# Quarter transfers moved to GpSimd's queue, a first quarter in four parts, and distances per group in a two-layer image kernel

## What was changed

- SyncE now issues only the loads of the first quarter (in four parts of one group each, 768 KB), the group loads and the constants sels in this stage. GpSimd issues the other quarter loads, all stores of normalised parts and quarters, the base stores, and the loads of the next image. Three one-element additions (tick) stand behind GpSimd's waits.
- The first quarter is loaded, normalised and stored in four parts; a group waits for its own part.
- GpSimd no longer normalises the last quarter; VectorE does all four. The order on VectorE is quarter 3 at group 2, quarter 2 at group 3, bases at groups 0, 1, 4, 5, statistics of the next image at groups 7, 8, 10, 12 and 13 (before: 9, 10, 12, 14, 15).
- Own squares, column sums (TensorE) and distances are made for each group inside the loop, with two alternating small buffers and PSUM banks 6 and 7.
- In the fold, the loads of images n+2 and n+3 wait for the first product of image n; before, the first of them waited for nothing and the others for the last product of image n-1.
- Semaphores of the moved transfers are no longer cleared per image; their waits count on with the image number b.

```diff
-        gi = arena[0:NW, 3072:3072 + GN].rearrange("p (g m) -> p g m", g=MG)
-        gt = arena[0:NW, 4224:4224 + GN].rearrange("p (g m) -> p g m", g=MG)
-        gif = arena[0:NW, 3072:3072 + GN]
+        gi = arena[0:NW, 40728:40872].rearrange("p (s m) -> p s m", s=2)
+        gt = arena[0:NW, 40872:40944]
...
-                def load_x1_quarter(i):
-                    sp.dma_start(xs[i].rearrange("p (r a) c -> p r (a c)", a=2),
-                                 pairs(x1d, 16 * i, 16)).then_inc(S[f"xs{i}"], 16)
-                load_x1_quarter(0)
-                load_x1_quarter(3)
-                load_x1_quarter(1)
-                sp.dma_start(sels, cst_d[:, lay["sel"][0]:lay["sel"][0] + 21 * NW]).then_inc(S["sels_loaded"], 16)
-                def quarter(i):
-                    return xs[i].rearrange("p (r a) c -> p r (a c)", a=2)
-                def store_quarter(i):
-                    if i < 3:
-                        sp.wait_ge(S["gn_ready"], 2 + i)
-                    else:
-                        sp.wait_ge(S["quarter_ready"], 1)
-                    sp.dma_start(pairs(xnd[PAD:PAD + IMG], 16 * i, 16), quarter(i)).then_inc(S[f"xn_stored{i}"], 16)
-                def store_base(i):
-                    sp.wait_ge(S[f"base_ready{i}"], 1)
-                    sp.dma_start(pairs(x1d, 16 * i, 16), quarter(i)).then_inc(S[f"base_stored{i}"], 16)
+                def x1_part(j):
+                    return xs[0].rearrange("p (r a) c -> p r (a c)", a=2)[:, 4 * j:4 * j + 4, :]
+                for j in range(4):
+                    sp.dma_start(x1_part(j), pairs(x1d, 4 * j, 4)).then_inc(S[f"x1_loaded{j}"], 16)
                 planes = xnd[PAD:PAD + IMG].rearrange("(y h w) -> h y w", y=H, w=C)
-                store_quarter(0)
                 sp.wait_ge(S["fk_padded"], 2)
                 for g in range(MG):
-                    if g % 4 == 0:
-                        sp.wait_ge(S[f"xn_stored{g // 4}"], 16)
+                    if g < 4:
+                        sp.wait_ge(S[f"part_stored{g}"], b * 16 + 16)
+                    elif g % 4 == 0:
+                        sp.wait_ge(S[f"xn_stored{g // 4}"], b * 16 + 16)
                     if g >= 2:
                         sp.wait_ge(S["r_done"], g - 1)
...
                         sp.dma_start(fk[g % 2][0:HM, 8 * ki:8 * ki + 8, 2:2 + C],
                                      planes[ki:ki + HM, 8 * g:8 * g + 8, :]).then_inc(S[f"fk_loaded{g % 2}"], 16)
                     if g == 1:
-                        store_quarter(1)
-                    if g == 2:
-                        store_quarter(3)
-                        store_base(0)
-                    if g == 3:
-                        sp.wait_ge(S["base_stored0"], 16)
-                        load_x1_quarter(2)
-                    if g == 4:
-                        store_base(1)
-                    if g == 6:
-                        store_quarter(2)
-                    if g == 7:
-                        store_base(3)
-                    if g == 8:
-                        store_base(2)
-                        sp.wait_ge(S["base_stored1"], 16)
-                        load_quarter(xnext, 0, next_loaded)
-                    if g == 9:
-                        sp.wait_ge(S["base_stored2"], 16)
-                        load_quarter(xnext, 1, next_loaded)
-                    if g in (11, 13):
-                        i = (11, 13).index(g)
-                        sp.wait_ge(S["next_read"], i + 1)
-                        load_quarter(xnext, 2 + i, next_loaded)
+                        sp.dma_start(sels, cst_d[:, lay["sel"][0]:lay["sel"][0] + 21 * NW]).then_inc(S["sels_loaded"], 16)
                 for i in range(4):
-                    sp.wait_ge(S[f"base_stored{i}"], 16)
+                    sp.wait_ge(S[f"base_stored{i}"], b * 16 + 16)
...
                     if n + 2 < NF:
-                        if n >= 2:
-                            sp.wait_ge(S["y_ready"], y_at(n - 1, 8))
+                        sp.wait_ge(S["y_ready"], y_at(n, 0))
                         load_image(n + 2)
...
-                pool.wait_ge(S["rows_ready"], 2)
-                pool.wait_ge(S["xs3"], 16)
-                pool.tensor_tensor(xs[3], xs[3], mr, ALU.subtract).then_inc(S["quarter_chain"], 1)
-                pool.wait_ge(S["quarter_chain"], 1)
-                pool.tensor_tensor(xs[3], xs[3], rr, ALU.mult).then_inc(S["quarter_ready"], 1)
+                def quarter(i):
+                    return xs[i].rearrange("p (r a) c -> p r (a c)", a=2)
+                def x1_quarter(i):
+                    pool.dma_start(quarter(i), pairs(x1d, 16 * i, 16)).then_inc(S[f"xs{i}"], 16)
+                def store_normed(i, made):
+                    pool.wait_ge(S["xn_ready"], made)
+                    pool.dma_start(pairs(xnd[PAD:PAD + IMG], 16 * i, 16), quarter(i)).then_inc(S[f"xn_stored{i}"], 16)
+                def store_base(i):
+                    pool.wait_ge(S[f"base_ready{i}"], 1)
+                    pool.dma_start(pairs(x1d, 16 * i, 16), quarter(i)).then_inc(S[f"base_stored{i}"], 16)
+                def next_quarter(i):
+                    pool.dma_start(xg[i % 2].rearrange("p (r a) c -> p r (a c)", a=2),
+                                   pairs(xnext, 16 * i, 16)).then_inc(next_loaded[i % 2], 16)
+                for j in range(4):
+                    pool.wait_ge(S["xn_ready"], j + 1)
+                    pool.dma_start(pairs(xnd[PAD:PAD + IMG], 4 * j, 4),
+                                   quarter(0)[:, 4 * j:4 * j + 4, :]).then_inc(S[f"part_stored{j}"], 16)
+                x1_quarter(1)
+                x1_quarter(3)
+                store_normed(1, 5)
+                store_base(0)
+                pool.wait_ge(S["base_stored0"], b * 16 + 16)
+                pool.tensor_tensor(tick[:, 1:2], tick[:, 0:1], tick[:, 0:1], ALU.add)
+                x1_quarter(2)
+                store_base(1)
+                pool.wait_ge(S["base_stored1"], b * 16 + 16)
+                pool.tensor_tensor(tick[:, 2:3], tick[:, 0:1], tick[:, 0:1], ALU.add)
+                next_quarter(0)
+                store_normed(3, 6)
+                store_normed(2, 7)
+                store_base(3)
+                store_base(2)
+                pool.wait_ge(S["base_stored2"], b * 16 + 16)
+                pool.tensor_tensor(tick[:, 3:4], tick[:, 0:1], tick[:, 0:1], ALU.add)
+                next_quarter(1)
+                for i in (2, 3):
+                    pool.wait_ge(S["next_read"], i - 1)
+                    next_quarter(i)
...
-                def normalise(i):
-                    dve.wait_ge(S[f"xs{i}"], 16)
-                    link(nc.vector.tensor_tensor(xs[i], xs[i], mr, ALU.subtract))
-                    nc.vector.tensor_tensor(xs[i], xs[i], rr, ALU.mult).then_inc(S["gn_ready"], 1)
+                def normalise(a, loaded, count):
+                    dve.wait_ge(loaded, count)
+                    link(nc.vector.tensor_tensor(a, a, mrow[:, 0:1, :].to_broadcast([128, a.shape[1], C]), ALU.subtract))
+                    nc.vector.tensor_tensor(a, a, rrow[:, 0:1, :].to_broadcast([128, a.shape[1], C]), ALU.mult).then_inc(S["xn_ready"], 1)
                 cr = crow[:, :, :].rearrange("p (x a) c -> p x (a c)", x=1).to_broadcast([128, 16, 2 * C])
                 def base(i):
-                    dve.wait_ge(S[f"xn_stored{i}"], 16)
+                    if i:
+                        dve.wait_ge(S[f"xn_stored{i}"], b * 16 + 16)
+                    else:
+                        for j in range(4):
+                            dve.wait_ge(S[f"part_stored{j}"], b * 16 + 16)
                     both = xs[i].rearrange("p (r a) c -> p r (a c)", a=2)
                     link(nc.vector.tensor_tensor(both, both, cr, ALU.mult))
                     nc.vector.tensor_tensor(xs[i], xs[i], mr, ALU.add).then_inc(S[f"base_ready{i}"], 1)
-                normalise(0)
-                normalise(1)
+                def own_squares(g):
+                    if g >= 2:
+                        dve.wait_ge(S["sq_done"], g - 1)
+                    nc.vector.tensor_tensor(gi[:, g % 2, :], gs[:, g, :], c_("i72", NW), ALU.mult).then_inc(S["gi_ready"], 1)
+                    dve.wait_ge(S["gi_ready"], g + 1)
+                    link(nc.vector.tensor_reduce(sqm[:, g:g + 1], gi[:, g % 2, :], AX, ALU.add))
+                def distances(g):
+                    dve.wait_ge(S["sq_done"], g + 1)
+                    link(nc.vector.tensor_scalar(gt, bank[6 + g % 2][0:NW, 0:NW], sqm[:, g:g + 1], None, ALU.add))
+                    link(nc.vector.scalar_tensor_tensor(gt, gs[:, g, :], -2.0, gt, ALU.mult, ALU.add))
+                    link(nc.vector.tensor_tensor(gt, gt, c_("bmask", NW), ALU.mult))
+                    nc.vector.tensor_reduce(d8[:, g, :], gt.rearrange("p (j c) -> p c j", j=9), AX, ALU.add).then_inc(S["d_ready"], 1)
+                    dve.wait_ge(S["d_ready"], g + 1)
+                for j in range(4):
```

(82 more changed lines are left out.)

## What the kernel has to compute

```python
motif = patches.reshape(B, G, 9, Cg, L)              # G = 16, Cg = 8, 3x3 shifted views
gram = jnp.einsum('bgjcl,bgjdl->bgjcd', motif, motif)
sq = jnp.einsum('bgjcl,bgjcl->bgjc', motif, motif)
d2 = sq[..., :, None] + sq[..., None, :] - 2.0 * gram
nn_idx = jnp.argmin(jnp.where(eye, jnp.inf, d2), axis=-1)
u_max = jnp.max(nn_idx, axis=-1)
c_max = jnp.sum(nn_idx == u_max[..., None], axis=-1)
motif_nn = jnp.take_along_axis(motif, u_max[..., None, None], axis=3)
term = jnp.floor(motif * motif_nn * c_max[..., None, None] / Cg)
out = fold(motif * batch_mask + term)                # the shifted views added back
x = x + out
```

## The kernel as it stood

| what | value |
|---|---|
| time, median of 3 runs | 17947.04 us (17943.02 to 17965.79) |
| the profiled execution's own time, and its span | 17945.4 us, 17943.6 us |
| busy: PE, DVE, ACT, POOL | 82%, 61%, 32%, 15% |
| chain that ended last: PE, DMA, DVE, issue | 58%, 16%, 14%, 7% |
| second image: first and last matmul of the distance stage's groups | 3479.8 us, end at about 3861.6 us |
| one group on PE without waits (L1303 and L1308, then L1289 and L1292) | 14.2 + 0.6, then 2.4 + 1.1 us |
| second image: end of the statistics chain ahead of the first normalising step (L979) | 3430.2 us |
| a 768 KB store to x_rows, issue to landing (median) | 4.3 us |
| GpSimd, one gather of 128 rows (L628); of 32 rows (L636) | 2.01 us; 0.85 us (shortest seen) |

### Profiler output for the unedited kernel

One profiled execution on the slowest core, in us unless ns is written; L12 is line 12 of the kernel. 1 busy time (PEld: TensorE's weight loads), 2 busy tenths in 40 slices (PEclk: granted clock), 3 DMA queues, 4 the chain that ended last, 5 costly groups with the idle time before them and its releaser, 6 DMA issues.

```text
span 17943.6 us, 190545 instructions
## 1 busy us (share of the span) xinstructions
PE 14678.2 (82%) x75288; PEld 9559.1 (53%) x75288; DVE 10989.0 (61%) x18019; ACT 5659.3 (32%) x8880; POOL 2746.0 (15%) x1749
## 2 busy tenths in 40 slices
PE   8877898778897788977889778897788977889778
PEld 3556445654456544565445654456544565445654
DVE  7544876448763487644866348663486634866348
ACT  3223332233332333323333223332233323333223
POOL 0011400114001140011300113001130011300113
PEclk9878998789987899878988789887898878988789
DMA  2255612556225562255621556215562155621656
GB/s 66 63 139 158 159 42 60 144 157 156 44 59 146 156 155 43 59 147 157 152 46 56 148 159 150 47 55 154 153 149 48 54 156 152 152 44 54 165 147 148
DMA packets 1196624, 2018.55 MB, mean 112 GB/s; under 512 B 43810, under 2 KB 1034402, under 8 KB 1195684
## 3 DMA queue, kind: packets, MB, share of 16 engines
q1 hardware_dynamic: 1115812, 1533.96, 32.6%
q0 software_dynamic: 79872, 471.93, 11.3%
HBM read 1502.39 MB, written 503.32 MB: 112 GB/s over the span
## 4 chain that ended last, share of the span: by engine, by line
PE 58%; DMA 16%; DVE 14%; issue 7%; SPq 2%; ACT 1%; POOL 1%; POOLq 0%; DVEq 0%; ACTq 0%
PE bank L1208 17%; DMA arena<-x_normed,idxr 11%; PE bank L1303 9%; PE bank L1229 6%; PE bank L1230 6%; PE bank L1261 5%; PE bank L1242 5%; DVE arena L1121 5%; DVE arena L1110 4%; DMA arena<-x_normed 2%; PE bank L1289 1%; SPq L483 1%; DVE arena L1135 1%; PE bank L1270 1%; PE bank L1272 1%
## 5 line engine op out<-in xcount | busy, mean ns | idle before, releaser
L1345 PE MATMUL bank<-arena,cst 128*128 128x380 f32 x9120 | 3354.9, 513 | 684.2 <-DVE arena L1121 683.6
L926 DVE SCALAR_TENSOR_TENSOR arena<-arena,dwt 128x512 f32<-128x512 f32 x5376 | 3593.9, 746 | 0.0
L1208 PE MATMUL bank<-arena,diag 128*128 128x512 f32 x6912 | 3061.0, 597 | 0.0
L1303 PE MATMUL bank<-arena 126*120 126x216 f32 x9728 | 1911.1, 358 | 1081.3 <-issue 656.6
L1345 PEld LDWEIGHTS bank<-arena,cst 128*128 128x128 f32 x9120 | 1775.1, 201 | 1864.5 <-DVE arena L1121 840.5
L822 ACT ACTIVATE arena<-arena 128x1520 f32<-128x1520 f32 (+2 forms) x1152 | 1670.7, 1452 | 3479.3 <-DVE arena L1110 3247.9
L1110 DVE SCALAR_TENSOR_TENSOR arena<-arena,small 128x1520 f32<-128x1520 f32 (+2 forms) x1152 | 2008.3, 1775 | 750.2 <-DMA arena<-x_normed,idxr 505.1
L1303 PEld LDWEIGHTS bank<-arena 126*120 126x120 f32 x9728 | 1833.4, 190 | 1132.3 <-issue 1089.8
L1208 PEld LDWEIGHTS bank<-arena,diag 128*128 128x128 f32 x6912 | 1279.5, 189 | 1775.5 <-issue 1775.5
L636 POOL DMA_INDIRECT arena<-x_normed,idxr x896 | 1578.2, 1761 | 2687.1 <-DVE arena L1110 2581.0
L1121 DVE SCALAR_TENSOR_TENSOR arena<-arena 128x1520 bf16<-128x1520 f32 (+2 forms) x1152 | 1932.4, 1712 | 14.5 <-ACT arena L822 12.1
(11 more groups left out here) (161 smaller groups left out, 12397.5 us busy)
## 6 DMA issues: line engine op xcount, KB each, us to landing
arena<-x_normed SPq DMA_DIRECT2D x384, 756.0 KB
arena<-in_x SPq DMA_DIRECT2D x36, 3072.0 KB, 16.5
v_pieces<-arena SPq DMA_DIRECT2D x128, 768.0 KB, 3.3
arena<-v_pieces SPq DMA_DIRECT2D x192, 512.0 KB, 20.2
arena<-in_x SPq DMA_DIRECT2D x128, 768.0 KB, 5.9
x_rows<-arena SPq DMA_DIRECT2D x128, 768.0 KB, 4.3
arena<-x_rows SPq DMA_DIRECT2D x32, 3072.0 KB, 18.0
x_normed<-arena SPq DMA_DIRECT2D x32, 3072.0 KB, 12.1
```

What stands on the lines that cost most here:

```text
L926: ins = nc.vector.scalar_tensor_tensor(a, tap(t, j), dwt[:, t, j:j + 1], a, ALU.mult, ALU.add)
L1208: last = mm(bank[6 + q % 2][:, :], diag[:, t - 6, j, :], pre[:, t, j // 3:j // 3 + 4, j % 3:j % 3 + 128], start=(j == 0), stop=(j == 8))
L1303: mm(bank[g % 2][0:120, 0:216], st[0:HM, w:w + WB, :], f[0:HM, :, w:w + WB + 4], start=(w == 0), stop=(w == WM - WB))
L1345: last = mm(dst, wgt, rows(src)[:, a:z, kj:kj + WM], start=False, stop=(k == 8), skip_group_check=True)
```

## Expected

TensorE was taken to bound the middle of the distance stage, with idle time from SyncE's single queue. The terms gave together 85 us an image, 680 us in all: 17270 us, 17040 to 17640 us 8 times in 10.

## Measured

New time over old: 0.9656, so faster.

The changed kernel takes 17327.86 us (median of 4 runs, 17323.37 to 17337.81), the kernel before 17945.03 us; the ratio is 0.9656, 95% interval 0.964 to 0.9673, so 617 us less. The profiled execution took 17331.43 us, its span is 17329.7 us.

What follows compares the result with a forecast made beforehand.

Steps and rivals of the forecast that it cites:

- start 18: Start of the distance stage: loading, normalising and storing the first quarter in 768 KB parts saves 18 us an image.
- middle 42: Middle of the distance stage: three TensorE gaps, 77 us together, from waiting in SyncE's queue; 42 us an image saved.
- end 22: End of the distance stage: DVE is on the path for 25.7 us, about 3 us remain; 22 us saved.
- first gathers of the fold 3: Fold: delaying its first loads gives the first gathers perhaps 3 us an image.
- left-over loads would be late by sharing the DMA engines: Middle of the distance stage: the bytes stay, so a group's load that meets a quarter is late by some 5 us.
- some of this is given back by sharing the DMA engines with the other parts: Start of the distance stage: sharing DMA engines with the other parts reduces the saving, counted as 18 us.
- The rival: GpSimd's descriptor writing, 25 us a quarter, only cancels the gain; at 30 us, 18550 us; chance of slower 0.10.

## Review

### Why the prediction held in total and not in its terms

The forecast was 17270 us (17040 to 17640) and the time is 17328 us. The sum of 85 us an image came out as about 76 us, but of the four terms (start 18, middle 42, end 22, first gathers of the fold 3) only two are right in size, one is off by a factor of six, one has the wrong sign, and the second largest contribution was not in it. Without that one, 22.1 us an image in the attention, the terms add up to 54 us: that the total came so close is luck.

**Main cause: SyncE's order, in the middle of the stage.** Before, one engine's program held the group loads and the large transfers with their waits; where a large transfer had to wait for its data, the next group load was issued 7 to 22 us late and then landed behind it, and TensorE stood 81.4 us an image. With the large transfers on GpSimd no load is issued late and it stands 27.3 us. The forecast said 42 us saved in the middle; it is 49.7, which over eight images is 398 of the 617 us. Two runs show that it is the order: in the kernel before, a base store moved from behind the loads of group 2 to behind those of group 4, with what hangs on it and the same queue and bytes, took the 23.0 us gap ahead of group 3 away and brought the time from 17960.0 to 17775.4 us; and the changed kernel with the quarters back on SyncE, in an order that suits their data, stood 3.0 us ahead of the groups, with a middle of 329.7 us in place of 335.8 and a time of 17171.6 us. There it stood another 20.6 us ahead of column sums, on a wait of VectorE, so that run shows that one queue can issue every load in time, and not that a single queue leaves TensorE no wait. That left-over loads would be late by sharing the DMA engines was also forecast: 27.3 us are left, where some 35 to 40 were counted, and in the largest gap left the DMA engines were busy all the time (share 1.02).

**End.** Forecast 22 us, measured 19.2. The mechanism held (distances inside the loop leave 3.3 us after the last combination, 22.5 before). The term was counted from the start of the last statistics at 3862.0; their first 3.1 us ran beside the last combination's matmuls and were not on the path. No run made this part alone; it is read from the two traces, and the kernels with the old end all show 32.3 us, those with the new one 13.1.

**Start.** Forecast 18 us, measured 3.0: the mis-sized term. The parts do what was said: normalising takes 3.5 us and the store 4.1, and up to the issue of the first group load some 22 us are won in the second image. But "some of this is given back by sharing the DMA engines with the other parts" named the wrong sharer and left it 3 to 5 us, where that load lost 20. GpSimd issues the loads of quarters 1 and 3 five microseconds after the load of group 0, and that load took 29.4 us in place of 9.4. Held back until the first two group loads had landed, these quarters let it land in 15.0 us, the start fell to 39.9 us (16.9 us under the kernel before, close to the forecast), and the time to 17253.6 us. The Trainium skill, page DMA: Bandwidth & Descriptors, section Queues, rings and completion order, says that each DMA engine takes turns between its queues and leaves one only after a whole packet. The trace agrees in that a load of the other queue, issued later, slowed one issued earlier; that the turns go by packets no run here shows.

**Fold.** Forecast 3 us faster, measured 17.7 us slower. The fold takes 16 slices of an image in pairs, and the change lets the loads of the next pair wait for the first product of this one. The term looked at the first gathers alone, and those did come sooner: the second tap of the first pair started 5.9 us earlier. By the end of that pair nothing is left of it (0.1 us, against the changed kernel with the old wait). In the later pairs the loads are issued some 5 us later than before, from 3.3 us ahead of the pair's first product to 1.8 us behind it; the fourth product then starts 3.6 to 5.3 us later in its pair, and each of the next six pairs loses 2 to 4.5 us. That the loads slow the gather for that product, which runs at the time, is read from this order. With the old wait put back the fold took 608.0 us in place of 631.8, and the kernel 17148.1 us: this one line costs 180 us of what the change won.

**What was missing: the place of the arena.** The attention's matmuls are 22.1 us an image faster, though no line of them changed. The change adds a tensor of 16 bytes, which moves every tensor behind it by 32 bytes, the arena (the large on-chip tensor that holds most data) from byte 59104 to 59136 of each partition; these addresses come from the allocation, no trace shows them. With that tensor alone, unused, the kernel before took 17732.4 in place of 17948.4 us: 216 us, over a third of the 617 us measured. It is 22.3 us an image in these matmuls and 5.0 us in the fold. The path: TensorE pauses for some microseconds every 128 matmuls there, with no wait of the program that the profile shows, while the loads of v run; rows of 512 bytes took the DMA engines 94.7 ns each before, 75.3 after and 74.9 with the padding alone, and the pauses shrank with them (429.7 us in 69 pauses, 253.6 in 66 and 252.0 in 68). Each of these pauses ends 1.3 to 2.1 us after a packet of 16384 bytes of the instruction queue has landed, and the stretch has one such packet for every 128 matmuls. So TensorE most likely waits there for its instructions; that the rows of v hold the packet back is argued from the times shrinking together, and no run takes the loads of v away.

**The rival.** The strongest way to a slower kernel was GpSimd's descriptor writing, at 12 ns a row worked out from gathers, 25 us a quarter. A quarter's issue took about 1.2 us. The price per row of a gather does not carry over to a plain transfer, and it was not a price to begin with: it set the longest gather of 128 rows (2.01 us, median 1.43) against the shortest of 32 rows (0.85 us, median 1.66).

Put together from the runs: padding -216 us, the fold's wait +180 us, the stage's 71.9 us an image -575 us, in all -611 of the 617 us measured.

### What to carry to other kernels

An engine that issues transfers works through one program, so a transfer that must wait for its data holds up every load behind it: put each transfer where its data is surely there, or give the waiting ones a queue of their own; then look at what now shares the DMA engines with the load that the next stage starts on, and hold the others back until it has landed. A moved wait decides which transfers run at the same time, also in a stage that nobody meant to change; compare such stages mark by mark before crediting a total. When a change adds or resizes an on-chip tensor, look up where the tensors behind it now begin, and time the padding by itself.

### What the runs showed of the hardware that was not expected

- A shift of 32 bytes on chip changed the time of a DMA row of 512 bytes from 94.7 to 74.9 ns (means over all 196608 such rows); rows of 1536 bytes took 72.4 and 71.7 ns, gathered rows of 7680 bytes 523.1 and 518.9 ns. Rows of 768 bytes did not gain (41.2 and 41.7 ns). By the allocation the faster arena begins at a multiple of 256 bytes, the slower one 224 bytes past one. The Trainium skill, page DMA: Bandwidth & Descriptors, section How a descriptor splits into AXI transactions, says of reads that a descriptor that starts off a multiple of 256 bytes begins with a partly used transaction, whose unused bytes still cost beats. By its beats of 32 bytes a row of 512 bytes that starts 224 past such a multiple would cost 23 in place of 16, an estimate of 1.44 times; the trace has 1.26 times, and the shifted end here is the written one. One shift was tried, so which multiple matters stays open.
- In the attention's Gram matmuls TensorE stood 69 times for 1.9 to 9.0 us in the kernel before, with nothing in the program to wait for, each time until 1.3 to 2.1 us after a packet of the instruction queue had landed.
- GpSimd's queue moved the quarters in larger packets: 377.5 MB left SyncE's queue with 247296 packets (1115812 - 868516), about 1530 bytes each, and came to GpSimd's with 84992 (164864 - 79872), about 4440 bytes each. A base store still took 14.4 us to landing there, against 11.1 us on SyncE before; which part of that is the queue and which the busier engines was not separated.
